# Shared tiles read transposed rows from a stored copy; group 3's router work moves two passes ahead

## The edit

The transposed rows `h2T` of each group are stored to a new DRAM array, `turned_dram`. A shared item now loads these 128 x 512 values into `xe`, ScalarE and VectorE make the high and low parts straight from `xe`, and TensorE transposes nothing for it; experts go on as before. The buffer `h2T` may be written again only when its store is done. The transposes and logits of group 3 move from pass 4 to pass 2, its counts from pass 6 to pass 4, with the VectorE and ScalarE work that belongs to them; its scatters are issued before the third add and no longer before the fourth.

```diff
@@ -87,2 +87,4 @@
     h2_dram = nc.dram_tensor("h2_dram", [TD, D], F32, kind="Internal").ap()
+    turned_dram = nc.dram_tensor("turned_dram", [NT * P, D], F32, kind="Internal").ap()
+    turned_rows = turned_dram.rearrange("(t p) (k c) -> p t k c", p=P, c=P)
     ga_dram = nc.dram_tensor("ga_dram", [P, D], F32, kind="Internal").ap()
@@ -386,2 +388,5 @@
 
+        def routed_before(m):
+            return m - shared_before(m)
+
         wbuf = [at(o * KB, f"wbuf{u}", [P, WORDS]) for u, o in enumerate((94, 24, 41))]
@@ -450,6 +455,6 @@
         AFTER_BANKS = (5, 4, 7, 0, 1, 2, 3, 5, 6, 7, 0)
-        WITH_PASS = {0: [*four("th", 2), ("lg", 2, 0)], 2: [("pos", 2, 0)], 4: [*four("th", 3), ("lg", 3, 0)],
-                     6: [("pos", 3, 0)]}
+        WITH_PASS = {0: [*four("th", 2), ("lg", 2, 0)], 2: [("pos", 2, 0), *four("th", 3), ("lg", 3, 0)],
+                     4: [("pos", 3, 0)]}
         WITH_BANKS = (5, 7, 4)
-        SCATTER_AT = {0: 1, 1: 2, 3: 3}
+        SCATTER_AT = {0: 1, 1: 2, 2: 3}
         ROUTED_AT = 5
@@ -490,2 +495,3 @@
         h2_out = [sem(f"h2_out{it}") for it in range(NGRP)]
+        turned_out = [sem(f"turned_out{it}") for it in range(NGRP)]
         h2t_mm = sem("h2t_mm")
@@ -522,6 +528,9 @@
                 wait_alone(pool, xe_in[m % XB], m // XB * 16)
-                wait_alone(pool, xt_mm, m - XB + 1)
+                if item(m - XB)[0] == "routed":
+                    wait_alone(pool, xt_mm, routed_before(m - XB) + 1)
+                else:
+                    wait_alone(pool, xt_lo, shared_before(m - XB) + 1)
             kind, n = item(m)
             if kind == "shared":
-                pool.dma_start(xe[m % XB][:, :], h2_rows[:, n, :]).then_inc(xe_in[m % XB], 16)
+                pool.dma_start(xe[m % XB][:, :], turned_dram[n * P:(n + 1) * P, :]).then_inc(xe_in[m % XB], 16)
                 return
@@ -643,2 +652,8 @@
 
+                def store_turned(it):
+                    sp.wait_ge(h2t_out, it * KD + KD)
+                    for t in range(GT):
+                        sp.dma_start(turned_rows[:, it * GT + t, :, :], h2T[:, :, t * P:(t + 1) * P])\
+                            .then_inc(turned_out[it], 16)
+
                 def beside_last():
@@ -670,2 +685,3 @@
                     store_x1(1)
+                    store_turned(0)
                     store_h2(1)
@@ -673,2 +689,3 @@
                     load_x(3)
+                    store_turned(1)
 
@@ -714,3 +731,5 @@
                 store_h2(2)
+                store_turned(2)
                 store_h2(3)
+                store_turned(3)
                 sp.wait_ge(dest_ready, NGRP)
@@ -719,2 +738,3 @@
                     sp.wait_ge(h2_out[it], 16)
+                    sp.wait_ge(turned_out[it], 16 * GT)
                     sp.wait_ge(out_base[it], 16)
@@ -779,4 +799,3 @@
 
-                pool.wait_ge(h2_out[0], 16)
-                pool.wait_ge(h2_out[1], 16)
+                pool.wait_ge(turned_out[0], 16 * GT)
                 pool.wait_ge(o_done, START + (LAST_IT + 1) * TB)
@@ -787,2 +806,3 @@
                 pool.wait_ge(y_mm, NGRP * GT)
+                pool.wait_ge(turned_out[1], 16 * GT)
                 for m in range(2, XB):
@@ -794,6 +814,8 @@
                     if m < FIRST - XB:
-                        pool.wait_ge(h2_out[(m + XB) // GT], 16)
+                        pool.wait_ge(turned_out[(m + XB) // GT], 16 * GT)
                         gather(pool, m + XB)
                     elif m == ROUTED_AT:
-                        pool.wait_ge(h2_out[NGRP - 1], 16)
+                        for it in range(NGRP):
+                            pool.wait_ge(h2_out[it], 16)
+                            pool.wait_ge(turned_out[it], 16 * GT)
                         pool.wait_ge(tok_ready, 1)
@@ -1049,7 +1071,7 @@
 
-                    if m is None:
+                    if m is None or item(m)[0] == "shared":
                         return
+                    pe.wait_ge(x1_done, NGRP * GT)
                     pe.wait_ge(xe_in[m % XB], (m // XB + 1) * 16)
                     wait_for(pe, xt_out, m)
-                    wait_for(pe, xt_lo, shared_before(m))
                     for k in range(KD):
@@ -1100,2 +1122,4 @@
                         parts = [wd_of(w) for w in sh_parts[q]]
+                    if n == 0:
+                        pe.wait_ge(pos_read, 2)
                     if q == 0 and last_in_bank(m) is not None:
@@ -1112,3 +1136,3 @@
 
-                pe.wait_ge(x1_done, NGRP * GT)
+                pe.wait_ge(x1_done, (NGRP - 1) * GT + 1)
                 turn_rows(0)
@@ -1179,2 +1203,4 @@
                         act.wait_ge(lg_mm, it)
+                        if k == 0:
+                            act.wait_ge(turned_out[it - 1], 16 * GT)
                     act.wait_ge(h2t_mm, it * KD + k + 1)
@@ -1217,6 +1243,6 @@
                         exp_logits(2)
-                    elif n == 4:
+                    elif n == 2:
                         for k in range(KD):
                             keep_h(3, k)
-                    elif n == 5:
+                    elif n == 3:
                         exp_logits(3)
@@ -1268,4 +1294,4 @@
                         return
-                    act.wait_ge(xt_mm, m + 1)
                     if item(m)[0] == "routed":
+                        act.wait_ge(xt_mm, routed_before(m) + 1)
                         if m >= 2:
@@ -1276,3 +1302,6 @@
                             act.wait_ge(u_mm, last_unit[shared_item[shared_before(m) - 1]] + 1)
-                        nc.scalar.copy(xeT_parts[0][:, :, :].rearrange("p k c -> p (k c)"), psum[:, 0, :])\
+                        else:
+                            act.wait_ge(y_mm, NGRP * GT)
+                        act.wait_ge(xe_in[m % XB], (m // XB + 1) * 16)
+                        nc.scalar.copy(xeT_parts[0][:, :, :].rearrange("p k c -> p (k c)"), xe[m % XB][:, :])\
                             .then_inc(xt_out, 1)
@@ -1576,2 +1605,4 @@
                         pick(2, [1, 2])
+                        for t in range(2, GT):
+                            normalize(3, t)
                     elif n == 2:
@@ -1579,7 +1610,4 @@
                     elif n == 3:
-                        for t in range(0, 4):
-                            normalize(3, t)
-                    elif n == 5:
                         pick(3, [1, 2])
-                    elif n == 6:
+                    elif n == 4:
                         count(3)
@@ -1593,2 +1621,4 @@
                         pick(2, [0])
+                        for t in range(0, 2):
+                            normalize(3, t)
                     elif n == 2:
@@ -1597,7 +1627,6 @@
                         place(2)
-                    elif n == 5:
                         pick(3, [0])
-                    elif n == 6:
+                    elif n == 4:
                         pick(3, [3, 4])
-                    elif n == 7:
+                    elif n == 5:
                         place(3)
@@ -1666,3 +1695,3 @@
                         dve.wait_ge(u_mm, last_unit[shared_item[shared_before(m) - 1]] + 1)
-                    nc.vector.tensor_tensor(xeT_parts[1][:, :, :].rearrange("p k c -> p (k c)"), psum[:, 0, :],
+                    nc.vector.tensor_tensor(xeT_parts[1][:, :, :].rearrange("p k c -> p (k c)"), xe[m % XB][:, :],
                                             xeT_parts[0][:, :, :].rearrange("p k c -> p (k c)").bitcast(F32),
@@ -1723,3 +1752,3 @@
                     kind, e = item(m)
-                    if n == 2 * FIRST - 1:
+                    if n == 2 * FIRST - 2:
                         take_slots()
```

More of the change, by code:

```diff
@@ L1597, in in_pass @@
                         place(2)
+                        pick(3, [0])
+                    elif n == 4:
+                        pick(3, [3, 4])
                     elif n == 5:
-                        pick(3, [0])
-                    elif n == 6:
-                        pick(3, [3, 4])
-                    elif n == 7:
                         place(3)
```

## What the kernel has to compute

```python
h = _layernorm(x) * (1 + cb) + sb
logits = h @ gate_w.T
topk_w, topk_idx = jax.lax.top_k(softmax(logits), 6)
# tokens are placed in their experts' lists in order, at most 128 per expert
d = (silu(buf @ w_gate) * (buf @ w_up)) @ w_down          # per expert
y = sum over k of topk_w[:, k] * d[expert k, place k]
y = y + (silu(h @ sh_gate.T) * (h @ sh_up.T)) @ sh_down.T
x = x + gb * y
```

## Baseline

| | |
|---|---|
| time, median of 3 | 1428.06 us (1422.22 to 1430.72) |
| profiled execution, own time | 1425.81 us |
| its span | 1424.1 us |
| TensorE busy (PE) | 1345.5 us, 94% |
| VectorE busy (DVE) | 838.0 us, 59% |
| ScalarE busy (ACT) | 598.4 us, 42% |
| GpSimd busy (POOL) | 391.6 us, 27% |
| moved by DMA | 266.07 MB, mean 187 GB/s |
| chain that ended last | PE 60%, DMA 21%, DVE 8%, issue 7% |

### One profiled run, no edit

The page is one execution under the profiler, slowest core; times in us unless marked ns, Lnnn a source line. Parts: engine busy times, 40 slices in busy tenths (PEclk is TensorE's granted clock), DMA queues, the critical chain, the costliest instruction groups (busy, mean ns, idle before and its releaser), DMA issues.

```text
span 1424.1 us, 24235 instructions
## 1 busy us (share of the span) xinstructions
PE 1345.5 (94%) x8816; PEld 944.2 (66%) x8816; DVE 838.0 (59%) x1672; ACT 598.4 (42%) x1303; POOL 391.6 (27%) x364
## 2 busy tenths in 40 slices
PE   6999999999999998878778999999999999999997
PEld 3456565666666564564677977777777777777786
DVE  3556566665657565788756246556566565665662
ACT  2256666565657563542312134333343332433331
POOL 0120201011010270006865523332323234223231
PEclk9999999999999999999889999999999999999999
DMA  8672515151422396326214189899899998998952
GB/s 332 155 209 69 121 30 119 38 119 39 109 79 68 78 175 207 137 64 224 90 46 144 36 270 336 257 338 349 247 346 287 312 341 257 348 351 251 343 119 33
DMA packets 85910, 266.07 MB, mean 187 GB/s; under 512 B 14688, under 2 KB 15072, under 8 KB 76256
## 3 DMA queue, kind: packets, MB, share of 16 engines
q1 hardware_dynamic: 38352, 172.98, 36.8%
q0 software_dynamic: 24016, 47.55, 15.9%
q10 hardware_dynamic: 23424, 43.98, 9.2%
HBM read 191.97 MB, written 41.58 MB: 164 GB/s over the span
## 4 chain that ended last, share of the span: by engine, by line
PE 60%; DMA 21%; DVE 8%; issue 7%; ACT 2%; POOL 1%; POOLq 0%; DVEq 0%; SPq 0%; ACTq 0%
DMA out<-arena,slot_tok 18%; PE psum L883 12%; PE psum L1067 8%; PE psum L910 8%; PE psum L1107 6%; PE psum L898 6%; PE psum L923 5%; PE psum L1072 5%; PE psum L973 2%; DMA out<-arena 2%; PE psum L1056 1%; DVE arena2b L1383 1%; PE psum L900 1%; PE psum L987 1%; PE psum L830 1%
## 5 line engine op out<-in xcount | busy, mean ns | idle before, releaser
L1067 PE MATMUL psum<-wbuf,arena 128*128 128x352 f32 x1024 | 324.0, 459 | 0.0
L1383 DVE TENSOR_REDUCE arena2b<-psum 128x1 f32<-128x128 f32 (+7 forms) x256 | 191.9, 753 | 135.9 <-PE psum L900 133.9
L1067 PEld LDWEIGHTS psum<-wbuf,arena 128*128 128x128 f32 x1024 | 189.1, 190 | 87.3
L1168 ACT ACTIVATE arena2b<-psum,arena2b 128x128 f32<-128x128 f32 (+7 forms) x256 | 190.0, 743 | 130.0 <-DVE arena2b L1383 124.4
L1678 DVE TENSOR_TENSOR guT_lo<-psum,guT_hi 128x256 fp32r<-128x256 f32 x192 | 59.2, 350 | 276.1 <-ACT guT_hi L1287 275.8
L1295 ACT ACTIVATE arena<-psum 128x352 f32<-128x352 f32 x96 | 44.6, 465 | 405.2 <-PE psum L1067 260.3
L815 POOL DMA_INDIRECT out<-arena,slot_tok x64 | 105.7, 1651 | 334.0 <-DMA out<-arena,slot_tok 261.5
L910 PE MATMUL psum<-ident,arena2b 128*128 128x128 f32 x1152 | 173.9, 277 | 9.2 <-DVE arena2b L328 5.9
L883 PE MATMUL psum<-hT,wg 128*128 128x512 f32 x384 | 181.8, 601 | 0.4
L898 PE MATMUL psum<-ks,qs 128*128 128x512 f32 (+3 forms) x384 | 150.7, 451 | 6.5 <-ACT arena2b L1168 5.1
L328 ACT COPY arena2b<-psum 128x512 f32<-128x512 f32 (+2 forms) x192 | 101.8, 530 | 91.2 <-PE psum L910 90.6
(11 more groups left out here) (161 smaller groups left out, 2143.5 us busy)
## 6 DMA issues: line engine op xcount, KB each, us to landing
wbuf<-wgu SPq DMA_DIRECT2D x64, 1408.0 KB, 8.9
wbuf<-wd ACTq DMA_DIRECT2D x61, 512.0 KB, 5.6
qs<-arena2a SPq DMA_DIRECT2D x124, 128.0 KB, 2.3
ks<-arena2a SPq DMA_DIRECT2D x124, 128.0 KB, 2.4
wbuf<-wd ACTq DMA_DIRECT2D x61, 192.0 KB, 10.6
wm<-wmod SPq DMA_DIRECT2D x6, 1024.0 KB, 13.9
xs<-x SPq DMA_DIRECT2D x4, 1024.0 KB, 12.8
out<-boga POOLq DMA_DIRECT2D x32, 128.0 KB, 11.5
```

The costliest lines, as they stand in the source:

```text
L1067: last = nc.tensor.matmul(psum[:, 2 + up, 0:F], xeT[m % 2][:, k, :], gu_of(wbuf[e % WB])[:, k, cols], start=(k == 0), stop=(k == KD - 1))
L1168: nc.scalar.activation(prob[:, n % 4, 0:w], s_bank(n)[:, 0:w], ACT.Exp, bias=low[:, i % 2, h:h + 1], scale=-1.0, accum_out=den[:, i % 2, h ...
L1383: nc.vector.tensor_reduce(low[:, i % 2, h:h + 1], s_bank(n)[:, 0:(i + 1) * P], AX_X, ALU.min)\
```

## Timing with the edit

New time over old: 1.0028, so close to no change.

The kernel with the change takes 1429.55 us (median of 20 runs, 1423.39 to 1432.82); before takes 1424.51 us (median of 20, 1421.02 to 1430.72). The medians are 5.0 us apart; the ratio is 1.0028, with a 95% interval of 1.0017 to 1.0039: 4 us slower, where 8 us less were forecast. The forecast of 1420 us started from 1428.06 us, the median of 3 runs of before; its 20 runs have a median 3.5 us lower, so the same forecast counted from there is 1416.5 us. The profiled execution of the change took 1425.78 us, with a span of 1424.1 us, which happens to be the span that was profiled before. So the two traces end together although the medians do not: the traces show where time was lost and gained, and the totals are taken from the medians.

What follows compares the result with a forecast made beforehand. TensorE was taken to set the time from 770 us on; 5.6 us for transposes, 1.4 for the first tile and 1 for waiting make 8 us off 1428, giving 1420 us, 8 times in 10 between 1411 and 1429.

Steps and rivals of the forecast that it cites:

- Squeezing the router work into six passes neither removes nor adds work: Between 680 and 750 us, TensorE's 13.9 us of idle time was taken as it is, shifted to earlier passes.
- The way to slower: Passes 1 to 4: packed router work and the stored-copy wait stop TensorE, 14 us more idle, 1434 us; slower by over 0.5%: 0.10.
- 16 x 0.35 us for the transposes: Removing four transposes from each of 16 shared tiles saves TensorE 0.35 us per tile at full clock, 5.6 us.
- The first tile was to gain 1.7 us: First shared tile, loaded transposed, is copied before VectorE finishes its adds: 1.7 us instead of 0.35, so 1.4 us more.
- The list of experts' rows: Before the first expert, group 3's earlier places and scatters should bring the list forward by about 10 us.
- The term of 1 us for this wait: TensorE's wait for the first expert's rows, landing at 817.2 us, loses about 1 us as the list comes earlier.
- That TensorE sets the time from 770 us on: From 770 us TensorE is busy 43.58 of 44 and 100 of 100 us, so time taken off it shortens the end.

## Looking back

### Why the prediction was wrong

The main cause of the outcome: moving group 3's router work two passes ahead put three pieces of router work, group 2's counts and group 3's transposes and logits, in a row at the end of TensorE's pass 2 (passes are counted from 0, two to a shared tile), and that costs more than the stored rows earn: passes 0 to 7 took 91.32 us instead of 83.84 us. With the stored copy alone the kernel took 1421.29 us against 1424.40 us (ratio 0.9976); with the earlier router work alone 1427.52 us (1.0031); with the whole change 1.0028. With group 3's transposes, logits and what follows them moved back by one pass, the rest of the change as it is, the kernel took 1419.01 us against 1424.94 us (0.9959), and the stretch from the first shared pass to the first expert fell from 142.86 to 133.26 us.

- **"Squeezing the router work into six passes neither removes nor adds work", and so TensorE's 13.9 us of idle time from 680 to 750 us were taken as they were, and the clock with them. This is the step that failed.** The work is the same, but where it stands decides what waits for it and at what clock it runs. Of the 7.5 us that passes 0 to 7 lost, 2.3 us are idle time of TensorE (15.3 us before, 17.5 us after) and 5.2 us are busy time (68.6 us before, 73.8 us after), although it has less to do: the same matmuls in the old order, with the stored copy alone, are busy for 68.1 us. So the idle time was nearly what the prediction took it to be, and the larger part is the clock, which it put at nothing. Both come from the order: with the pieces moved back by one pass TensorE is busy for 68.9 us and idle for 12.8 us in these passes.
- **The order.** Each engine took its instructions in the order written. In the change VectorE works for 18.3 of the 20 us from 700 us on and then for 4.6 of the next 20; it sits for 14.12 us in front of an instruction that needs pass 3, with group 2's places, whose inputs are there, behind it. With a pass of products between the counts and the transposes it works for 10.5 us of the 20 us from 720 us on, and its longest wait is 6.15 us. TensorE waited for 2.12 us between its transposes, since the third of them goes into the bank of the counts; with the pass of products between, that wait is gone. Giving it another bank, all else as in the change, was not tried.
- **The clock.** The prediction saw a mean of 0.88 between 680 and 750 us and treated it as given. It fell to 0.77. TensorE waited for 1.88 us before 704.3 us, and from 705.4 to 715.5 us the granted clock was at half (1.2 GHz), with a wait of 3.56 us in it; it was back at 2.4 GHz from 715.6 to 718.9 us, and at half again from 719.0 to 732.6 us, after TensorE had gone into the wait of 2.12 us. Group 3's transposes and logits then took 12.8 us (716.85 to 729.61 us) where before they took 7.2 us; the logits alone took 7.06 us where group 2's took 3.76 us. With the pieces moved back by one pass the first fall is there all the same (at half from 705 to 714.8 us) and the second is not. With TensorE's waits filled by idle matmuls, all else as in the change, the logits took 3.76 us, passes 0 to 7 took 88.01 us, and the kernel 1422.70 us (0.9985): 3.3 us of the 7.5 us came back on balance, although some of the filling ran past its wait. The Trainium skill, page "TensorE: Matmul & The Clock Gate", section "Part 1: The HAM clock gate (the "warmup" mystery)", says that the throttled state is the default and that activity releases it; the trace agrees in part (a mean of 0.77 from 680 to 750 us without the filling, 0.90 with it), but the 7.06 us of logits, busy without a gap, did not release it.
- **The way to slower was named, but with the wrong parts and size.** The prediction's adverse case was twice the idle time in passes 1 to 4 and 1434 us, and gave slower by over 0.5% one chance in ten. The place and the direction were right. But from 680 to 750 us the idle time went from 13.9 to 16.2 us and not to 28 us, and the clock is not in this case. The wait for the stored copy before `h2T` is written again, its other half, cost nothing: each of the 16 stores landed in 2.6 to 4.8 us, and no wait of ScalarE's transposed copies was put down to one.
- **16 x 0.35 us for the transposes was right for the eight shared tiles among and behind the experts and wrong for the eight ahead of them.** From one shared tile among the experts to the next it is 96.01 us after 96.38 us before, 0.37 us less. But the pair of passes of a tile ahead of the experts went from 12.94 to 12.87 us, 0.07 us less, and with the stored copy alone all eight took 0.7 us less (138.08 after 138.82 us). There the transposes had stood in a wait: the down products of a tile go into the bank of the tile before, and VectorE frees it only after two steps of 0.62 and 0.61 us that begin when ScalarE has copied the hidden rows. With tiles 5 and 7 summed in a second bank, the pairs of tiles 5 and 6 took 12.60 and 12.49 us; tile 7, next to the experts, gained nothing. The term was 5.6 us; these parts come to 3.7 us, and the stored copy alone made the kernel 3.1 us faster.
- **The first tile was to gain 1.7 us and gained 0.4 us.** From the start of VectorE's last add to the first products it was 3.24 us (679.65 to 682.89) and is 2.84 us (678.62 to 681.46). The transposes and the copy had run beside VectorE's mean and variance of group 3's rows (0.69 and 0.38 us), which stand in front of the tile's low part in its program and now are what is waited for.
- **The list of experts' rows did not come forward by 10 us.** The last scatter was issued at 800.10 us before and at 805.16 us in the change, because group 2's 24 scatters, which start later now (741.2 us), still hold GpSimd until 773.4 us. TensorE's wait in front of the first expert went all the same: the last shared pass took 8.11 us and takes 6.69 us. VectorE turns the list into indices one pass sooner, and TensorE comes 2.6 us later (first expert at 824.32 us, before at 821.71 us). The term of 1 us for this wait came out (1.4 us), but not by the list that was to come 10 us sooner, so it was right by luck. GpSimd's timeline of before and then of the change, at the last scatter and the first gather for an expert:

```profile
800.10 0.97 POOL L775 DMA_INDIRECT slot_dram<-entry,dest_u  x1 [0.30 <-issue]
813.71 1.14 POOL L528 DMA_INDIRECT xe<-h_dram,slot_tok  x1 [10.78 <-issue]
```

```profile
772.42 0.98 POOL L795 DMA_INDIRECT slot_dram<-entry,dest_u  x1 [0.30 <-issue]
775.25 1.06 POOL L795 DMA_INDIRECT slot_dram<-entry,dest_u  x1 [0.30 <-issue]
805.16 0.97 POOL L795 DMA_INDIRECT slot_dram<-entry,dest_u  x1 [0.30 <-issue]
812.54 1.15 POOL L537 DMA_INDIRECT xe<-h_dram,slot_tok  x1 [3.63 <-issue]
```

- **That TensorE sets the time from 770 us on** held: it is busy for 43.46 of 44 us and 100 of 100 us after the change too.

What stays open: the median of the change lies 3.8 us above its own profiled execution, and that of before 1.3 us below its own. The experts' stage differs by a few us between profiled executions, in stretches that lie elsewhere each time (the longer spacing from one shared tile to the next is 95.9 to 97.3 us in nearly all places, once 98.4 and once 100.6). In the one of 100.6 us (the earlier router work alone) TensorE waits for 2.13 us at 1169.7 us for an expert's fetched rows, and the clock is at 0.83 in the 10 us from 1170 us on; no run isolates why rows come late in one execution and not in another. The two halves do not add up to the whole either: 0.9976 and 1.0031 come to 1.0007, the change has 1.0028, and the intervals leave it open whether that is more than noise. With the scatters back in front of the fourth add the change took 1425.30 us (1.0002); its trace shows no stretch before the first expert that is shorter than in the change, so whether the early scatters cost anything was not settled. It and the kernel with the pieces one pass later were run on another chip than the halves and the filling, each against before on its own chip.

### What to carry to other kernels

Equal work is not equal time when it moves in programs whose engines wait for each other: before you bring pieces forward, write down for each engine what stands right behind the piece and which other engine waits for that, and keep a stretch of independent products between two pieces that each wait (9.6 us here, for moving two pieces by one pass). Price the removal of a short instruction by the wait that follows it: where the next instruction waits for another engine anyway, only what reaches past that wait is earned (0.07 us of 0.35 us here, against 0.37 us where there was no such wait). When the granted clock is already under 1 in a stretch, compare busy time and not only idle time after a rearrangement there: here the same matmuls were busy for 5.7 us longer.

### What the runs showed of the hardware

- A row of 32 matmuls of 64 columns each, in f32, was busy from 722.80 us for 7.06 us without a gap and stayed at 1.2 GHz to its end; the shared products behind it, from 729.61 us on, ran at 2.4 GHz from 732.67 us (0.49 us each at first, then 0.32 us). After a start at full clock the same row took 3.76 us.
- The granted clock fell to half at 705.3 us, 1 us after a wait of 1.88 us had ended; in the 20.9 us before that wait (681.46 to 702.41 us) TensorE had waited only for 0.46 and 0.86 us.
- With matmuls of the identity by zeros, read by nobody, in TensorE's waits, the clock was at 0.95 from 720 to 740 us, where the change had 0.68 (it was still at 0.59 from 710 to 720 us), and the kernel was shorter although they add work.
- 16 stores of 256 KB in pieces of 512 bytes (8,447 more packets over the run than before, 94,357 after 85,910) landed in 2.6 to 4.8 us each and delayed nothing that the waits show.
